# An eight-core vision transformer: smaller and split constant loads, the Gram products ahead of the second low-rank mix, longer runs of zero rows, and the first layer's up products by halves of the tokens

### What does this kernel compute?

```python
h = tok(x)                                   # patches -> 192 channels, two RMS norms
h = layernorm(h + attn0(h))                  # softmax attention, gated position bias
h = layernorm(h + ffn0(h))                   # 8 experts, top 2, silu
h = layernorm(h + attn1(h))
h = layernorm(h + ffn1(h))                   # 8 experts, top 2, gelu

# ffn0: every expert is computed, the gates choose
hid = silu(einsum('td,edf->etf', tokens, w1))         # up,   192 -> 768
y   = einsum('etf,efd->etd', hid, w2)                 # down, 768 -> 192
out = einsum('te,etd->td', gates, y)

# attn1
dx = 0.5 * (left + right) - x
m  = tanh((x + dx * maa_x) @ maa_w1)                  # 5 low-rank mixes
mm = einsum('btcd,cde->cbte', m, maa_w2)
xk, xv, ... = x + dx * (maa_k + mm[1]), x + dx * (maa_v + mm[2]), ...
k, v, r, g = xk @ Wk, xv @ Wv, ...
kn   = k / norm(k)
gram = kn @ kn.T                                      # per head, 16 x 16
Pv   = solve(eye + exp(clip(temp * gram)), v)
y    = A @ Pv                                         # A: decayed r.k products
```

### What was edited?

- The late constants come in two loads: `iota8` and `join` behind the first pair, and the masks and shifts (`shift` to `upper`) behind the first part of attention 1's pack; the last 408 columns, from `image` on, are not loaded.
- The pack of attention 1 comes in two loads: `maa_w1`, `maa` and `w4` on 96 rows first, the rest after the masks.
- VectorE's preparation of attention 1 is split. Scaling `maa_w1` stays behind the last pair's sum; the folding of the value weights goes behind the copy of the token differences, and TensorE waits for it ahead of the value products instead of at the start of attention 1.
- The second low-rank mix goes behind the Gram products.
- Runs of zero rows: `y` 18 to 32, `norm` 8 to 9, `h0t` 6 to 8, `h2n` 8 to 7, `y1` 10 to 13, `y1t` 2 to 3; in the elimination 3 wide rows a step in place of 2, and later 2 in place of 1.
- In layer 0 the up products of a pair go: upper channels of tokens 0 to 31, their rest, upper channels of tokens 32 to 63, their rest. The shape of the stationary tile changes three times within a pair; before it changed once. Layer 1 keeps its order.

```diff
--- before.py
+++ after.py
@@ -46,7 +46,7 @@
 UP_BANKS, HELD = 4, 8
 GROUPS = HH // 2
 SCORE_BANKS, GRAM_FIRST, DECAY_FIRST, APART = slice(0, 3), 2, 5, 256
-WARM = dict(start=44, tok=16, y=18, norm=8, h0t=6, softmax=6, ctx=4, wo=24, x=4, h2=14, h2n=8, xd=8, knx=6, gs=6, ew=8, qk=5, y1=10, y1t=2, h3=10, h3n=5)
+WARM = dict(start=44, tok=16, y=32, norm=9, h0t=8, softmax=6, ctx=4, wo=24, x=4, h2=14, h2n=7, xd=8, knx=6, gs=6, ew=8, qk=5, y1=13, y1t=3, h3=10, h3n=5)
 
 
 def _columns(*spec):
@@ -61,17 +61,18 @@
     ("ident", 128), ("head6", HH), ("quad", 4), ("off_pair", 32), ("one", 1), ("euler", 1), ("rms_eps", 1), ("ln_eps", 1),
     ("fold_eps", 1), ("gn_eps", 1))
 LATE, NLATE = _columns(
-    ("shift", TOK), ("cums", 2 * TOK), ("image", 128), ("lower", 32), ("upper", 32),
-    ("iota8", 8), ("eye16", T), ("join", TOK),
-    ("own_channel", RH), ("to_even", 128), ("to_odd", 128))
+    ("iota8", 8), ("join", TOK), ("shift", TOK), ("cums", 2 * TOK), ("lower", 32), ("upper", 32),
+    ("image", 128), ("eye16", T), ("own_channel", RH), ("to_even", 128), ("to_odd", 128))
+ROUTED, MASKED_TO = LATE["shift"][0], LATE["image"][0]
 ROW, NROW = _columns(("b_proj", D), ("g_out", D), ("ln_gamma", D), ("ln_beta", D))
 SIDE, NSIDE = _columns(("posb", HH * T), ("gru", HH), ("bg", 8), ("gate_b", NEXP), ("ln_w", HC), ("ln_b", HC),
                        ("router", 2 * NEXP), ("gate", 2 * NEXP))
 XP, NXP = _columns(("x", PCH * TOK), ("gin", PCH), ("lucid", HH))
 ATT0, NATT0 = _columns(("wt", 2 * 3 * D), ("wg", 8), ("lora_a", 2 * 3 * RANK), ("wo", 2 * D))
 NEAR = ATT0["wo"][0]
-ATT1, NATT1 = _columns(("maa_w1", 2 * 160), ("maa_w2", 2 * D), ("maa", 12), ("w4", 2 * 4 * D), ("dw1", 2 * 64),
+ATT1, NATT1 = _columns(("maa_w1", 2 * 160), ("maa", 12), ("w4", 2 * 4 * D), ("maa_w2", 2 * D), ("dw1", 2 * 64),
                        ("dw2", D), ("wo", 2 * D))
+CHANNELS = ATT1["maa_w2"][0]
 
 
 def vit_tower(nc, early_consts, late_consts, rows, side_pack, x_pack, tok_w, att0_pack, att1_pack,
@@ -250,14 +251,14 @@
         unused = sb("unused", [128, 16])
         idle = sb("idle", [128, 128], BF16)
 
-        names = """ld_early ld_late ld_row ld_side ld_x ld_tok0 ld_tok1 ld_att0 ld_wo ld_att1 ld_b st_out
+        names = """ld_early ld_late ld_masks ld_mixes ld_row ld_side ld_x ld_tok0 ld_tok1 ld_att0 ld_wo ld_att1 ld_b st_out
             xg_ready xsum_ready tok_ss tok_y y_ready h0_ready gate_w_ready ones_set idle_set zeros_set
             a0_tr h0t_ready a0_low low_ready a0_gate a0_first k1_ready q1_ready v1_ready
             a0_k a0_q a0_v qk_ready gate_in gate_exp
             a0_s s_shift s_exp p_ready a0_pt pt_ready a0_ctx ct_ready a0_wo
             h1_ready x_ready ff_tr xm_ready xr_ready ff_lg lg_read top_in top_exp acc_init
             up_mm turned_ready h_ready gates_ready gates_t b1_tr first_b_ready dn_mm acc_add join_mm
-            h2_ready a1_tr own_ready diff_ready folded maa_tr maa_turned a1_mt mt_ready a1_mm xdx_ready
+            h2_ready a1_tr own_ready diff_ready maa_scaled folded maa_tr maa_turned a1_mt mt_ready a1_mm xdx_ready
             a1_k ksq_ready a1_n2 root_ready kn_ready scale_ready a1_gram gs_ready sys_in sys_exp
             a1_v v_ready parity_ready sys_ready others_set pivot_ready norm_ready
             a1_t1 t1_ready a1_w ew_ready a1_cs cs_ready ex_ready a1_r r_ready a1_g g_ready dk_ready
@@ -335,10 +336,12 @@
                 first_weights(0, p)
                 second_weights(0, p)
                 if p == 0:
-                    sp.dma_start(late[:], late_consts).then_inc(S["ld_late"], 16)
+                    sp.dma_start(late[:, 0:ROUTED], late_consts[:, 0:ROUTED]).then_inc(S["ld_late"], 16)
                     sp.dma_start(second_b[:], b2).then_inc(S["ld_b"], 16)
                     sp.dma_start(b1_rows[:], b1.rearrange("a p (f c) -> (a p f) c", f=FCH)).then_inc(S["ld_b"], 16)
-            sp.dma_start(att1[:], att1_pack).then_inc(S["ld_att1"], 16)
+            sp.dma_start(att1[0:HC, 0:CHANNELS], att1_pack[0:HC, 0:CHANNELS]).then_inc(S["ld_att1"], 16)
+            sp.dma_start(late[:, ROUTED:MASKED_TO], late_consts[:, ROUTED:MASKED_TO]).then_inc(S["ld_masks"], 16)
+            sp.dma_start(att1[:, CHANNELS:NATT1], att1_pack[:, CHANNELS:NATT1]).then_inc(S["ld_mixes"], 16)
 
             sp.wait_ge(S["dn_mm"], EP - 1)
             for p in range(EP):
@@ -521,17 +524,23 @@
                         pe.wait_ge(S["xm_ready"], l + 1)
                     o = [bank[(2 * p + a) % UP_BANKS][:, 0:2 * UPW].rearrange("p (u f j) -> p u f j", u=2, f=FCH)
                          for a in range(2)]
-                    for u in range(2):
+                    def main(u, alone):
                         for a in range(2):
                             for j in range(4):
                                 mm(o[a][32 * j:32 * j + 32, u], xm[:, 32 * u:32 * u + 32], w[:, a, :, j],
-                                   start=u == 0, stop=False)
+                                   start=alone or u == 0, stop=False)
+
+                    if l:
+                        for u in range(2):
+                            main(u, False)
                     for u in range(2):
+                        if l == 0:
+                            main(u, True)
                         for j in range(4):
                             for a in range(2):
                                 rows = slice(64 * a, 64 * a + D1)
                                 last = mm(o[a][32 * j:32 * j + 32, u], xr[rows, 32 * u:32 * u + 32], w[rows, 2, :, j],
-                                          start=False, stop=u == 1)
+                                          start=False, stop=l == 0 or u == 1)
                                 if u == 1 and j == 3:
                                     last.then_inc(S["up_mm"], 1)
 
@@ -597,7 +606,7 @@
                     keep_warm(WARM["h2n"], bank[4])
 
             def attention1():
-                pe.wait_ge(S["folded"], 1)
+                pe.wait_ge(S["ld_masks"], 16)
                 pe.wait_ge(S["h2_ready"], 1)
                 to_channels(h2, bank[0]).then_inc(S["a1_tr"], 1)
 
@@ -661,8 +670,10 @@
                 pe.wait_ge(S["own_ready"], 1)
                 low_mix(bank[7], 128, 160, 0)
                 pe.wait_ge(S["diff_ready"], 1)
+                pe.wait_ge(S["maa_scaled"], 1)
                 low_mix(bank[7], 128, 160, 1).then_inc(S["a1_mt"], 1)
                 own_keys(0)
+                pe.wait_ge(S["ld_mixes"], 16)
                 pe.wait_ge(S["mt_ready"], 1)
                 mixed(bank[2], MIX_ALONE)
                 own_keys(1)
@@ -673,7 +684,6 @@
                 for hh in range(2):
                     last = mm(bank[1][64 * hh:64 * hh + TOK, 0:HH], ksq[:, hh, :], c("head6", HC), start=True, stop=True)
                 last.then_inc(S["a1_n2"], 1)
-                low_mix(bank[6], 0, 128, 1).then_inc(S["a1_mt"], 1)
 
                 pe.wait_ge(S["kn_ready"], 1)
                 for g in range(GROUPS):
@@ -686,7 +696,9 @@
                                           knx[rows, a, hh, t], start=True, stop=True)
                 last.then_inc(S["a1_gram"], 1)
 
+                low_mix(bank[6], 0, 128, 1).then_inc(S["a1_mt"], 1)
                 offsets(bank[7], 2)
+                pe.wait_ge(S["folded"], 1)
                 halves(bank[0], own, 2, True, False)
                 pe.wait_ge(S["mt_ready"], 2)
                 mixed(bank[7], 2)
@@ -746,7 +758,7 @@
                 nc.tensor.transpose(bank[0][0:HC, 0:128], gb, c("ident")).then_inc(S["a1_gbt"], 1)
                 for k in range(9, 12):
                     pe.wait_ge(S["pivot_ready"], k)
-                    stay_warm(2, bank[2])
+                    stay_warm(3, bank[2])
                 pe.wait_ge(S["amt_ready"], 2)
                 mm(bank[5][0:TOK, 0:D], c("ident", TOK)[:, 0:TOK], h2[:], start=True, stop=False)
                 pe.wait_ge(S["gbt_ready"], 1)
@@ -755,7 +767,7 @@
 
                 for k in range(12, T):
                     pe.wait_ge(S["pivot_ready"], k)
-                    stay_warm(1, bank[2])
+                    stay_warm(2 if k < T - 1 else 1, bank[2])
                 pe.wait_ge(S["xt_ready"], 1)
                 solution = xt1.rearrange("p c (b i h) -> p b c i h", b=2, i=2)
                 for h in range(HH):
@@ -1113,9 +1125,9 @@
                     if p >= 2:
                         add(p - 2)
                 add(EP - 2)
+                add(EP - 1)
                 if l == 0:
-                    prepare_attention1()
-                add(EP - 1)
+                    scale_mixes()
                 dve.wait_ge(S["join_mm"], l + 1)
                 joined = bank[6][0:TOK, 0:D]
                 if l == 0:
@@ -1123,13 +1135,18 @@
                 else:
                     layer_norm(joined, final[:], "out_ready")
 
-            def prepare_attention1():
-
-                v.memset(t1[64:65, :], 1.0).then_inc(S["ones_set"], 1)
```

(13 more changed lines are left out.)

### What does the profiler show before the change?

One profiled execution on the slowest core, in us unless ns is written; L12 is line 12 of the kernel. 1 busy time (PEld: TensorE's weight loads), 2 busy tenths in 40 slices (PEclk: granted clock), 3 DMA queues, 4 the chain that ended last, 5 costly groups with the idle time before them and its releaser, 6 DMA issues.

```text
span 123.2 us, 3556 instructions; the slowest of 8 cores (119.0 to 123.2 us)
## 1 busy us (share of the span) xinstructions
PE 109.8 (89%) x1505; PEld 83.4 (68%) x1505; DVE 62.2 (50%) x255; ACT 47.0 (38%) x125; POOL 5.9 (5%) x17
## 2 busy tenths in 40 slices
PE   7994899989999998899999999968759999999960
PEld 7883896768777775568989989442346656677830
DVE  2605613403367224831258999999941306753232
ACT  4197212412532123556332001560010325799910
POOL 4000000000310000000000000040000301000000
PEclk9999755555999999999555555556995558999999
DMA  4889999999999940299999999700000000000000
GB/s 102 201 193 295 347 342 344 305 338 320 359 353 317 333 178 0 53 335 317 308 311 317 320 374 424 320 6 5 0 5 0 0 0 5 0 5 0 5 0 16
DMA packets 3815, 22.96 MB, mean 186 GB/s; under 512 B 468, under 2 KB 1074, under 8 KB 1624
## 3 DMA queue, kind: packets, MB, share of 16 engines
q1 hardware_dynamic: 3656, 22.65, 55.8%
q10 hardware_dynamic: 144, 0.09, 0.2%
HBM read 22.68 MB, written 0.05 MB: 185 GB/s over the span
## 4 chain that ended last, share of the span: by engine, by line
PE 63%; DVE 20%; DMA 6%; issue 3%; ACT 3%; SPq 2%; DVEq 0%
PE psum L551 14%; PE psum L527 10%; DMA side<-side_pack 6%; PE psum L533 6%; PE psum L359 6%; DVE second_l L1230 5%; DVE second_l L1237 4%; PE psum L437 3%; DVE second_l L1256 3%; PE psum L444 2%; PE psum L613 2%; DVE second_l L1266 2%; PE psum L632 2%; PE psum L467 1%; PE psum L650 1%
## 5 line engine op out<-in xcount | busy, mean ns | idle before, releaser
L551 PE MATMUL psum<-second_l,hid 128*64 128x192 f32 x192 | 17.3, 330 | 0.5 <-issue 0.5
L794 ACT ACT_TABLE_LOAD x13 | 16.7, 1283 | 1.4 <-PEq L1471 1.2
L359 PE MATMUL psum<-idle 128*64 128x128 bf16 x158 | 15.3, 258 | 1.7 <-ACT std L799 1.7
L1090 DVE STREAM_TRANSPOSE turned<-psum 128x384 f32<-128x384 f32 x16 | 8.6, 567 | 15.1 <-PE psum L533 13.9
L551 PEld LDWEIGHTS psum<-second_l,hid 128*64 128x64 f32 x192 | 13.4, 137 | 3.7 <-issue 2.1
L359 PEld LDWEIGHTS psum<-idle 128*64 128x64 bf16 x158 | 12.7, 135 | 3.6 <-ACT std L799 2.1
L860 ACT ACTIVATE hid<-turned,first_b 128x64 f32<-128x64 f32 x48 | 11.9, 336 | 4.6 <-issue 3.7
L527 PE MATMUL psum<-first_l,xm 128*32 128x192 f32 x256 | 13.3, 354 | 0.1
L527 PEld LDWEIGHTS psum<-first_l,xm 128*32 128x32 f32 x256 | 8.1, 117 | 3.5 <-issue 1.1
L1230 DVE TENSOR_TENSOR second_l<-second_l 128x128 f32<-128x128 f32 (+13 forms) x30 | 8.3, 280 | 0.2
L857 ACT ACTIVATE hid<-turned 128x384 f32<-128x384 f32 x8 | 4.0, 525 | 10.5 <-DVE turned L1090 10.5
(11 more groups left out here) (230 smaller groups left out, 153.9 us busy)
## 6 DMA issues: line engine op xcount, KB each, us to landing
first_l<-w_l SPq DMA_DIRECT2D x8, 1152.0 KB, 17.7
second_l<-w_l SPq DMA_DIRECT2D x8, 1152.0 KB, 19.9
att<-att_pack SPq DMA_DIRECT2D x1, 1478.0 KB, 31.6
second_l<-tok_w SPq DMA_DIRECT2D x2, 288.0 KB, 4.4
second_l<-att_pack SPq DMA_DIRECT2D x1, 439.5 KB
late<-late_consts SPq DMA_DIRECT2D x1, 368.0 KB, 13.5
second_l<-x_pack SPq DMA_DIRECT2D x1, 198.0 KB, 2.8
row<-rows SPq DMA_DIRECT2D x1, 192.0 KB, 7.1
```

Source lines behind the costliest of these rows:

```text
L359: mm(bk[0:64, 384:512], idle[:, 0:64], idle[:], start=True, stop=True)
L551: last = mm(bank[6 + p % 2][64 * a:64 * a + TOK, 0:D], hid[:, (2 * p + a) % HELD, f, :], w[:, a, f, :], start=f == 0, stop=f == FCH - 1)
L794: f(unused[:, loaded[0]:loaded[0] + 1], idle[:, 0:1], func)
L1090: v.transpose(turned[:, e % 2].rearrange("p f (u t) -> p u f t", u=2), bank[e % UP_BANKS][:, 0:2 * UPW].rearrange("p (u f j) -> p u f j", ...
```

### How fast was the old version?

| | |
|---|---|
| time, median of 3 runs | 125.78 us (123.81 to 126.11) |
| profiled execution | 125.07 us; its slowest core, 3, spans 123.2 us |
| spans, cores 0 to 7 | 119.0, 120.9, 120.7, 123.2, 122.2, 121.7, 121.2, 120.2 us |
| mean granted TensorE clock, cores 0 to 7 | 0.842, 0.783, 0.843, 0.778, 0.745, 0.745, 0.774, 0.766 |
| busy on core 3 | TensorE 109.8 us (89%), VectorE 62.2, ScalarE 47.0, GpSimd 5.9 |
| chain that ended last | TensorE 63%, VectorE 20%, DMA 6%, issue 3%, ScalarE 3% |
| DMA | 22.96 MB, 186 GB/s over the span |

### Did it help?

The edit saved 4.5% of the run time.

The changed kernel takes 119.53 us (median of 4 executions, 117.66 to 126.88) where the kernel before takes 124.87 us beside it (123.81 to 126.11). The ratio is 0.955, with a 95% interval of 0.943 to 0.967: faster by 4.5%. A ratio with an interval leaves out the slow executions (one die over 1% longer than the other at a lower clock, or a time over 1.5% above the kernel's fastest), while medians here are over all executions and give 0.957. In the changed kernel's execution of 126.88 us cores 2 and 3 spanned 123.4 and 124.9 us at mean clocks of 0.763 and 0.751; it has no trace, so where they lost their clock is not shown. The time lies 0.3 us under the range that was forecast, and 3.1 us under its likeliest value. In the profiled execution of the changed kernel (120.17 us) core 3 is the slowest with 118.2 us; the other seven span 114.3 to 115.4 us.

What follows compares the result with a forecast made beforehand. TensorE's clock was taken as the bound: core 3 would reach about 118 us, but core 4 or 5, gaining only 1.5 us, would limit at 120.7 us; plus 1.9 us between span and time, 122.6 us, range 119.8 to 125.2.

Steps and rivals of the forecast that it cites:

- The first zero rows keep the clock: At the first norm, 14 more rows fill 0.97 us of 1.73 us idle; cores 1 and 3 keep their clock.
- The loads and the folding: At attention 1's start, smaller loads give a core keeping its clock 1.5 us; folding, 1.1 us, leaves there too.
- The late zero rows: Behind the elimination, three more zero rows may save the clock's fall on some cores, 0.5 us on the slowest.
- Which core would be slowest: Cores 4 and 5, losing clock near 22 us, gain only 1.5 us; one becomes slowest, span near 120.7 us.
- Core 3 near 118 us: Over the whole kernel, core 3, the slowest before, would come to about 118 us.
- The changes of tile shape: In layer 0's up products, two added changes a pair, 8 in all, cost 0.3 us.
- The Gram order: In attention 1, the new order only swaps two pieces of TensorE work.

Runs made afterwards that it cites:

- the halves alone: The kernel before with only the new order of the layer 0 up products; 124.18 us (122.69 to 127.66) beside 123.97 us.

### Why was the prediction partly right, and too small?

**The first zero rows keep the clock: right, and the largest part for the slowest core.** The prediction said that 14 more rows would fill most of a wait of 1.73 us at the first norm, so that two cores would no longer run attention 0 at half clock. In the changed kernel's profiled execution no core falls before 20 us. With these rows alone put back, three of eight cores fell and closed layer 0 at 54.8 to 55.8 us instead of 48.7 us at the latest, and the kernel took 125.23 us beside 124.96 us before. Over eight traces 7 of 32 cores fell between 13 and 16 us with the rows of before and none of 32 with the longer ones. As the time is that of the slowest of eight cores, it is enough that one of them falls. How the rows do it is less clear than the prediction had it. It took 69 ns for a row from a run of 12 that lasted 0.83 us, but runs of 6, 8 and 18 rows took 0.52, 0.63 and 1.17 us, about 54 ns for each further row, so 14 rows fill 0.76 us and not 0.97. Waits of 0.51 to 1.01 us stayed on five cores of the changed kernel, which kept their clock; with the rows put back a core with 1.07 us fell and two with 1.52 and 1.56 us did not. So the longer rows make the fall rarer, and these runs don't give a length of the wait at which it comes.

**The loads and the folding: right, and of use only with the rows.** The prediction said that cores which keep their clock meet the pack of attention 1 and the folding, and that smaller loads give that back. With the zero rows alone all cores closed layer 0 at 48.2 to 49.5 us, TensorE standing still for 1.35 to 2.87 us until the load and the folding were done; that kernel took 122.59 us beside 123.97 us. In the changed kernel this wait is 0.61 us on every core and the mean core closes layer 0 1.3 us sooner (47.69 against 49.02 us), near the 1.5 us that the prediction gave. With loads and folding alone the mean core of the profiled execution closed layer 0 1.75 us sooner than before, but the kernel took 125.59 us beside 123.97 us, with the slowest core at a mean clock of 0.740 to 0.792 in the four of its six executions that took 125 us and more; those have no trace. Averaged over all cores and executions of one occasion, a core's span fell by 1.6 us with the rows alone, by 0.6 us with the loads and folding alone, and by 4.6 us with both and the Gram order (119.24 to 114.59 us): the parts are worth more together than apart.

**The late zero rows: the step that failed.** The prediction gave 0.5 us for the rows in and behind the elimination on core 3, and nothing on cores 4 and 5, from which it took its time. They are worth 2.3 us on the mean core: with them put back the part from the end of layer 0 to the end took 69.95 us on average instead of 67.62 us, six cores made the first up products of layer 1 in 2.79 us instead of 1.51 us, and the kernel took 121.57 us beside 124.96 us, a ratio of medians of 0.973 where the whole change has 0.957. The price was in the rows that were read (2.72 us against 1.44 us for one group), but it was counted for one group on some cores; in fact the half clock lasted over the last products of attention 1, the zero rows ahead of layer 1 and the first pair. The prediction also spoke of three more rows there, while the change adds six wide rows in the elimination (16 to 22 of them in the profile) and four short ones behind it. With the wide rows TensorE had no idle time ahead of the rise: on core 1 of the changed kernel it was busy from 75.6 to 86.3 us, and its clock went from 0.50 to 1.00 at 82.1 us. The Trainium skill, TensorE: Matmul & The Clock Gate, section "What's actually happening", says that the throttled clock is the default and that activity releases it; the trace agrees, as it was zero rows, whose results nothing uses, that TensorE multiplied from 77.4 to 81.4 us ahead of that rise.

**Which core would be slowest: wrong.** The prediction took cores 4 and 5 as the new limit at 120.7 us, because their clock fell near 22 us where no row is added, and gave them only 1.5 us. They spanned 114.5 and 115.3 us, 7.7 and 6.4 us less. Most of this, 5.4 and 6.1 us, lies behind the end of layer 0: about 2.3 us of it is what the late rows are worth on the mean core, and the rest goes with a clock of 0.81 at which these cores stood in both expert stages before, with 72.9 us for that part against 70.1 us on the mean of cores 0 to 3. The prediction kept that in their times without naming it. It came in no other profiled execution, the one with the old up order included, so it is neither the change's doing nor a floor. The Trainium skill, TensorE: Matmul & The Clock Gate, section "Seeing it yourself", tells of a limiter that takes a whole die to 13/16 of the clock once three of its cores run dense products. The level (0.81) and the die agree with this case's trace; why it came in that execution alone no run here shows.

**Core 3 near 118 us: the number came true, not its parts.** It spans 118.2 us and is still the slowest. All of its gain lies ahead of the end of layer 0 (52.99 to 48.01 us); behind it there is none (70.17 and 70.15 us), as it made the first up products of layer 1 at half clock in both kernels. For what the kept clock saves on it the prediction gave no term of its own, so that this sum came out is partly luck.

**The changes of tile shape: too cheap.** The prediction counted 0.3 us for eight more changes, because the profile showed no gap at one. The chain of waits has 2.55 us for a pair with three changes and 2.25 us with one: 0.15 us for each, 1.2 us in all. The Trainium skill, TensorEngine Tiling (Array Packing), section "Key Properties", says that changing the tiling mode drains TensorE; the price agrees with that, though the records of the products overlap across a change. In the whole time it can't be told from the spread: the halves alone took 124.18 us beside 123.97 us, and the old order put back into the changed kernel 119.79 us (116.08 to 122.34). Whether the change would be faster without them stays open.

**The Gram order: nothing speaks against it.** The prediction took it as a swap that costs nothing. From the first offsets of attention 1 to the first multiplication of the elimination, core 3 took 12.85 us before (55.59 to 68.44 us) and 12.81 us after (50.61 to 63.42 us). It wasn't tried alone.

The main cause is thus the clock, in two places. The first rows keep it in attention 0 on the cores that lost it; the late rows bring it back for the end of attention 1 and the start of layer 1. With the first rows put back the kernel stands at 1.002 of the time before, with the late rows put back at 0.973, and with neither put back at 0.957, so they are worth 0.045 and 0.016 of the ratio. (By the ratios with an interval the first rows are worth 0.035: 0.990 against 0.955.) On the mean core both cost about the same: spans averaged 117.2 us with the first rows put back, 117.1 us with the late ones, 120.2 us in the kernel before beside them. But the slowest core averaged 123.0 us with the first rows put back, as in the kernel before (122.8 us), and 120.3 us with the late ones. The smaller loads and the earlier last sum let the sooner start of the experts count. These worths were taken by undoing one part each, on other occasions than the changed kernel's own runs, and they overlap with the loads, so they don't add up to the whole. The change makes a fall rarer and doesn't rule it out: in the execution of 126.88 us two cores of the changed kernel had mean clocks of 0.763 and 0.751.

### What carries over to other kernels?

Look at the granted clock of every core, not of the slowest one in one execution: with eight cores the time is a maximum, and a wait that costs one core in four its clock costs nearly every execution (23 of 88 cores, in all of 11 executions, with the first rows put back). Fill such a wait with zero rows that end before the wait does, and price a fall of the clock over all the work up to its recovery, not over one group of products. Then look at what the faster engine meets next, since each of the two repairs here, zero rows and loads, gave 1% or nothing alone.

### What did the runs show of the hardware?

- The length of one idle time doesn't tell the clock behind it. With the first rows put back, cores 5 and 3 of one execution fell to 0.50 near 14 us after waits of 1.57 and 1.07 us and stayed there for 20.5 us, while cores 7 and 4 kept 1.00 past 22 us after 1.56 and 1.52 us. In the kernel before core 1 fell with 1.03 us, and core 5 kept it with 1.30 us. Only the count is clear: 7 of 32 cores fell between 13 and 16 us with the shorter runs of zero rows, none of 32 with the longer ones.
- A core at half clock can stay there though it is busy nearly all the time: with two wide rows a step in the elimination core 0 stood still, after 76.8 us, for 0.38 us near 81 us and 0.37 us near 88 us, and was at 0.50 from 53 to 97 us. With three, cores 1 and 4 of the changed kernel had no idle time from 75.7 to 86 us and went to 1.00 at 82 us.
- In the kernel before, the slowest core spans 2.8 us more than the mean core (mean of 7 executions); its mean clock was 0.76 to 0.82, that of the fastest core 0.83 to 0.89.
- Changing between stationary 128x32 and 64x32 costs 0.15 us (a pair with three changes took 2.55 us in the chain of waits, with one 2.25 us), though matmul records in the timeline overlap across it.
